# Reordered queue entries in two attentions, and scores handed over two at a time in the first

### What does this kernel compute?

```python
x = x + tanh(g_xattn[0]) * L0_xattn(layernorm(x), ctx, ctx, ...)   # 16 heads of 16, softmax over 512 "features"
x = x + tanh(g_ffn[0])   * L0_ffn(layernorm(x), ...)
x = x + tanh(g_xattn[1]) * L1_xattn(layernorm(x), ctx, ...)        # 32 query heads, 8 key groups, masked, 256 tokens
x = x + tanh(g_ffn[1])   * L1_ffn(layernorm(x), ...)
# attention, both layers: softmax(q k^T / sqrt(HD)) v, then an output projection
```

### Which lines change?

In the issue order of the DMAs, the shift row of the next batch's first half goes ahead of entries it used to stand behind (in the second attention ahead of the 12 stack DMAs and a query write; in the first ahead of a values store and a key write), and the load of the context moves to the middle of the step. In the first attention the items of TensorE are reordered so that the transposes of the maxima (`"s"`) come at slot 25 instead of 27, with the copy of the shift at slot 26 instead of 28; the score tile becomes one tile of two banks with one exponential of 1024 columns for both products. In the second attention GpSimd splits the keys before it normalises the previous batch's output (the input of the output projection).

```diff
@@ -69,8 +69,8 @@
     SCALE = float(HD) ** -0.5
     MATS = ("q", "k", "v", "m")
     ITEMS = [("q", 2, 0, (1, 3)), ("k", 2, 0, (5, 7)), ("s", 0, 1, (9,)), ("q", 2, 1, (11, 13)),
-             ("k", 2, 1, (15, 17)), ("v", 1, 0, (19,)), ("v", 1, 1, (21,)), ("m", -1, 0, (23, 25)),
-             ("s", 1, 0, (27,)), ("m", -1, 1, (29, 31))]
+             ("k", 2, 1, (15, 17)), ("v", 1, 0, (19,)), ("m", -1, 0, (21, 23)), ("s", 1, 0, (25,)),
+             ("v", 1, 1, (27,)), ("m", -1, 1, (29, 31))]
     stack_q, stack_k, od_dram, rec_dram = scratch
 
     with ExitStack() as ctx:
@@ -116,7 +116,7 @@
         on_hl = m.sb("on_hl", [P, 2, CH, N], F16)
         xr = m.sb("xr", [P, CH, N], F32)
 
-        ps_s = [m.ps(f"ps_s{e}", [P, N], F32) for e in range(2)]
+        ps_s = m.ps("ps_s", [P, 2, N], F32)
         ps_m = [m.ps(f"ps_m{i}", [P, 2, N], F32) for i in range(2)]
         ps_o = m.ps("ps_o", [P, N], F32)
         ps_x = m.ps("ps_x", [P, N], F32)
@@ -228,7 +228,7 @@
                 settle()
                 sp.wait_ge(s["kwr"], 16 * (t + 1))
                 settle()
-                until(sp, "p2", 2 * SLOTS * (b - 2) + (c + 1) * SLOTS)
+                until(sp, "p2", SLOTS * (b - 2) + (c + 1) * SLOTS // 2)
                 settle()
                 js = slice(PR * c, PR * c + PR)
                 for e in range(2):
@@ -327,20 +327,20 @@
                     swap(b + 2, "q", 1)
                 if has(b + 1) and not first:
                     stack(b + 1, 1, 1 - par)
+                if has(b + 3) and not (fixed(b) and b == -3):
+                    load_context(b + 3)
                 if has(b):
                     values_out(b, 1)
                 if has(b + 2):
                     swap(b + 2, "k", 1)
+                    stack(b + 2, 0, par)
                     write(b + 2, "q", 1)
-                    stack(b + 2, 0, par)
-                if has(b + 3) and not (fixed(b) and b == -3):
-                    load_context(b + 3)
+                if has(b + 1):
+                    shift_row(b + 1, 0, 1 - par)
+                if has(b):
+                    values_out(b, 2)
                 if has(b + 2):
                     write(b + 2, "k", 1)
-                if has(b):
-                    values_out(b, 2)
-                if has(b + 1):
-                    shift_row(b + 1, 0, 1 - par)
 
             steps(sp, step)
             store(B - 1)
@@ -424,16 +424,17 @@
                 j = 2 * g + pr
                 if t % (SLOTS // 2) == 0:
                     pe.wait_ge(s[f"shiftrow{j // PR}"], 32 * (b + 1))
+                until(pe, "ex", SLOTS * b + t)
                 for e in range(2):
-                    until(pe, "ex", 2 * SLOTS * b + 2 * t + e - 1)
                     at = slice(64 * e, 64 * e + ROWS + 1)
-                    nc.tensor.matmul(ps_s[e][:], kst[par][at, j, P * mc:P * mc + P], qst[par][at, j, :],
-                                     start=True, stop=True).then_inc(s["p2"], 1)
+                    last = nc.tensor.matmul(ps_s[:, e, :], kst[par][at, j, P * mc:P * mc + P], qst[par][at, j, :],
+                                            start=True, stop=True)
+                last.then_inc(s["p2"], 1)
 
             def values(b, k, par):
 
                 g, mc = k // NCH, k % NCH
-                pe.wait_ge(s["ex"], 2 * SLOTS * b + 4 * k + 4)
+                pe.wait_ge(s["ex"], SLOTS * b + 2 * k + 2)
                 if mc == 0:
                     until(pe, "odev", 4 * b + g)
                 for hl in range(4):
@@ -499,12 +500,11 @@
 
             def exponentials(b, t):
                 k, pr = t // 2, t % 2
+                act.wait_ge(s["p2"], SLOTS * b + t + 1)
                 if pr == 0:
                     until(act, "pv", GROUPS * b + k - 1)
-                for e in range(2):
-                    act.wait_ge(s["p2"], 2 * SLOTS * b + 2 * t + e + 1)
-                    nc.scalar.activation(pt[k % 2][:, 2 * pr + e, :], ps_s[e][:], ACT.Exp,
-                                         scale=SCALE).then_inc(s["ex"], 1)
+                nc.scalar.activation(pt[k % 2][:, 2 * pr:2 * pr + 2, :], ps_s[:], ACT.Exp,
+                                     scale=SCALE).then_inc(s["ex"], 1)
 
             def step(b, par):
                 for t in range(SLOTS):
@@ -530,7 +530,7 @@
                         normalise(b + 3, t - 22)
                     if t == 25 and has(b):
                         values_copy(b, 2)
-                    if t == 28 and has(b + 1):
+                    if t == 26 and has(b + 1):
                         shift_copy(b + 1, 0)
 
             steps(act, step)
@@ -617,9 +617,9 @@
                         reciprocals(b - 1)
                     if t == 14 and has(b + 3) and (not fixed(b) or b > -3):
                         moments(b + 3)
-                    if t in (19, 21) and has(b + 1):
-                        keep_v(b + 1, (t - 19) // 2, 1 - par)
-                    if t == 25 and has(b - 1):
+                    if t in (19, 27) and has(b + 1):
+                        keep_v(b + 1, (t - 19) // 8, 1 - par)
+                    if t == 23 and has(b - 1):
                         add_residual(b - 1, 0)
 
             steps(dve, step)
@@ -1941,20 +1941,21 @@
                     values_out(b, 0)
                 if has(b + 1) and not first:
                     stack(b + 1, 1, 1 - par)
+                if has(b + 3) and not (fixed(b) and b == -3):
+                    load_context(b + 3)
                 if has(b + 2):
                     write_k(b + 2)
                     write_q(b + 2, 0)
                 if has(b):
                     values_out(b, 1)
+                if has(b + 1):
+                    shift_row(b + 1, 0, 1 - par)
                 if has(b + 2):
                     stack(b + 2, 0, par)
-                    write_q(b + 2, 1)
                 if has(b):
                     values_out(b, 2)
-                if has(b + 1):
-                    shift_row(b + 1, 0, 1 - par)
-                if has(b + 3) and not (fixed(b) and b == -3):
-                    load_context(b + 3)
+                if has(b + 2):
+                    write_q(b + 2, 1)
 
             steps(sp, step)
             store(B - 1)
@@ -2343,11 +2344,12 @@
             def step(b, par):
                 if fixed(b) and b == 0:
                     pool.wait_ge(s["biased"], 2)
+                if has(b + 2):
+                    split_k(b + 2)
                 if has(b - 1):
                     normalise(b - 1)
                     bias_residual(b - 1)
                 if has(b + 2):
-                    split_k(b + 2)
                     split_q(b + 2, 0)
                 if has(b + 3):
                     deviation(b + 3)
```

### Where does the old version spend its time?

One profiled execution on the slowest core, in us unless ns is written; L12 is line 12 of the kernel. 1 busy time (PEld: TensorE's weight loads), 2 busy tenths in 40 slices (PEclk: granted clock), 3 DMA queues, 4 the chain that ended last, 5 costly groups with the idle time before them and its releaser, 6 DMA issues. The chain is left out here.

```text
span 3039.3 us, 52698 instructions
## 1 busy us (share of the span) xinstructions
PE 2416.7 (80%) x15697; PEld 957.9 (32%) x15768; DVE 2127.4 (70%) x4149; ACT 1694.7 (56%) x2466; POOL 1346.6 (44%) x1219
## 2 busy tenths in 40 slices
PE   3899999998996116999955888898988851499998
PEld 0222222222221113444423333333333210255554
DVE  3777778787782696888855666666656517688886
ACT  1577777776775356878832444444444320366665
POOL 6656667566621224555522224233232220366664
PEclk9899999999998558999977999898999975799999
DMA  3345455454432311222133333434433324212121
GB/s 117 108 135 147 144 151 140 141 157 133 136 114 75 119 56 53 62 66 67 54 101 81 111 115 108 120 109 120 121 105 111 95 75 173 67 63 62 62 62 49
DMA packets 271805, 310.23 MB, mean 102 GB/s; under 512 B 39664, under 2 KB 182704, under 8 KB 270384
## 3 DMA queue, kind: packets, MB, share of 16 engines
q1 hardware_dynamic: 271664, 308.59, 34.0%
HBM read 195.70 MB, written 95.42 MB: 96 GB/s over the span
## 5 line engine op out<-in xcount | busy, mean ns | idle before, releaser
L588 DVE TENSOR_REDUCE a_mx<-a_ps_m 128x2 f32<-128x1024 f32 x512 | 620.8, 1223 | 205.2 <-PE a_ps_m L416 203.7
L506 ACT ACTIVATE a_pt<-a_ps_s 128x512 f32<-128x512 f32 x1024 | 556.6, 598 | 234.0 <-PE a_ps_s L430 231.3
L2236 DVE CUSTOM_DVE_ANT_0 c_ps_m<-c_ps_m,c_hide 128x256 f32<-128x256 f32 x1024 | 403.3, 457 | 289.7 <-PE c_ps_m L2036 277.8
L2139 ACT ACTIVATE c_pt<-c_ps_s 128x1024 f32<-128x1024 f32 x256 | 262.0, 1023 | 376.6 <-PE c_ps_s L2053 376.2
L430 PE MATMUL a_ps_s<-a_qst,a_kst 49*128 49x512 f16 x1024 | 268.6, 398 | 64.8 <-DMA a_qst<-a_shift 46.3
L440 PE MATMUL a_ps_o<-a_pt,a_vt 128*32 128x512 f32 x2048 | 280.4, 620 | 0.9 <-ACT a_od L492 0.6
L416 PE MATMUL a_ps_m<-a_kst,a_qst 48*128 48x512 f16 x1024 | 239.3, 398 | 8.3 <-DVE a_mx L588 8.2
L1662 POOL TENSOR_TENSOR fint_it<-fint_g,fint_v 128x512 f32<-128x512 f32 x128 | 163.1, 1274 | 141.2 <-ACT fint_g L1503 106.6
L1282 POOL TENSOR_TENSOR fmx_it<-fmx_it,fmx_inv 128x2560 f32<-128x2560 f32 (+2 forms) x35 | 144.8, 4136 | 174.6 <-DVE fmx_inv L1220 174.6
L430 PEld LDWEIGHTS a_ps_s<-a_qst,a_kst 49*128 49x128 f16 x1024 | 72.5, 93 | 428.7 <-ACT a_pt L506 347.5
L2332 POOL TENSOR_TENSOR c_ob<-c_ob,c_rb 128x1024 f32<-128x1024 f32 x16 | 37.7, 2353 | 350.3 <-DMA c_rb<-c_recip 332.2
(11 more groups left out here) (220 smaller groups left out, 4891.6 us busy)
## 6 DMA issues: line engine op xcount, KB each, us to landing
a_values<-a_od SPq DMA_DIRECT2D x64, 256.0 KB, 2.6
c_values<-c_od SPq DMA_DIRECT2D x64, 256.0 KB, 2.2
a_qst<-a_stack_q SPq DMA_DIRECT2D x192, 64.0 KB, 2.8
a_kst<-a_stack_k SPq DMA_DIRECT2D x192, 64.0 KB, 2.8
c_qst<-c_stack_q SPq DMA_DIRECT2D x192, 64.0 KB, 2.3
a_x_t<-x SPq DMA_DIRECT2D x16, 512.0 KB, 5.7
a_c_t<-ctx SPq DMA_DIRECT2D x16, 512.0 KB, 4.5
a_swp_q<-a_raw_q SPq DMA_DIRECT2D x64, 128.0 KB, 2.1
```

The lines of the kernel that those rows point to most:

```text
L506: nc.scalar.activation(pt[k % 2][:, 2 * pr + e, :], ps_s[e][:], ACT.Exp, scale=SCALE).then_inc(s["ex"], 1)
L588: nc.vector.reduce_max(mx[:, qc, c, :, j % PR], ps_m[r % 2][:], axis=AX.X).then_inc(s["red"], 1)
L2139: nc.scalar.activation(pt[t % 2][:], ps_s[:].rearrange("p e (r n) -> p (e r) n", n=S), ACT.Exp, scale=SCALE).then_inc(s["ex"], 1)
L2236: last = nc.vector.tensor_tensor_reduce(at, at, hide[par][:, qc, :], 1.0, HIDE, ALU.add, ALU.max, mx[:, qc, c, e, j % PR:j % PR + 1])
```

### How long did it take before?

| what | before |
|---|---|
| median of three executions | 3041.09 us |
| profiled execution, its time / its span | 3041.12 us / 3039.3 us |
| first attention, roughly | 80 to 960 us of the span |
| second attention, roughly | 1600 to 2370 us of the span |
| PE busy, whole span | 2416.7 us (80%) |
| DVE / ACT / POOL busy | 2127.4 / 1694.7 / 1346.6 us |
| granted TensorE clock, mean | 0.898 |
| other ScalarE operations among the exponentials of one step, first attention | 12, of 0.57 to 0.73 us each |

### What did the forecast say?

The prediction took TensorE to set the pace in both attentions, stopping about once a step for the shift row. Gains of 105 us (second) and 40 us (first), less 5 us, gave 140 us net: 2901 us, range 2865 to 2975.

### What happened to the run time?

New time over old: 0.9513, so faster.

The changed kernel takes 2890.32 us (median of four executions, 2885.62 to 2898.26) beside 3039.24 us for the kernel before, which has a fourth execution here: a ratio of 0.9513, 95% interval 0.9487 to 0.9538. The profiled execution spans 2891.9 us, 147.4 us less than before. Executions of the kernel before, over all runs, lie between 3019.17 and 3053.63 us, so a difference of some 10 us between two such stretches is not settled.

The account below looks back on a forecast made before the run.

Parts of the forecast that it names:

- the shift row is ready early and only the queue delays it: Both attentions: the shift is ready early, its issue queued behind twelve stack issues, a query write or a key write.
- the two slots that were forecast: Both attentions: moved ahead in the queue, the shift row should land about two slots before it is needed.
- pairing is neutral: First attention: one score tile with one exponential is close to neutral, about 3.0 us for two slots against 3.10 us.
- The 5 us that the forecast took as lost: First attention: with one tile, twelve other ScalarE operations a step can push the scores; 5 us in all lost.
- 40 us were forecast from the idle time alone: First attention: 40 us gained from 46.3 us of idle TensorE, about 3 us for each of 16 steps.
- nothing from them: The earlier context load and key split only shorten GpSimd waits that TensorE does not see: no gain.
- 111 us in 700 us: Second attention: thirteen TensorE waits and five weight-load waits for the shift row, together 111 us in 700 us.
- The 7.4 us a step: Second attention: the 111 us of waits expressed per step, from which 110 to 120 us could be had.
- 105 us were forecast there: Second attention: 105 us gained, with nearly all waits for the shift row gone and the stack keeping several slots of slack.
- the forecast 140: Whole kernel: the net gain of 140 us, after taking 5 us as lost to pairing.
- The 0.18 us: First attention, kernel before: the second score product of a slot waits 0.18 us for an exponential.
- Its case for a slower kernel, 3060 us: Lost double buffer delays first attention 115 us, second's wait moves to the stack: near 3060 us; chance of slower 0.07.

### Why was the prediction right, and where a step of it failed?

The forecast was 2901 us, in a range of 2865 to 2975; the changed kernel took 2890.32 us.

The measured cause. Of the gain of 149 us some 90 us lie in the second attention, and nearly all of them come from the order of the DMA issues. An entry that waits holds up every entry behind it, and the shift row stood behind twelve stack DMAs and more: in one step it was written at 1999.53 us and issued at 2010.22 us, and TensorE stopped about once a step, 81.5 us in all. Moving that one entry in the second attention, in the kernel before, gave 41 us by the medians (45 by the ratio); putting it alone back in the changed kernel cost 59.6 us. The context load's new place is worth another 37.5 us in the second attention, and together with the key split on GpSimd 50 us; 41 and 50 us make up the 90. The first attention gave about 54 us (47.0 in its body, 7.1 at its start). Without the pairing its body went from 852.0 to 794.4 us: TensorE's idle time fell from 62.6 to 25.3 us and its busy time from 789.4 to 769.1 us for the same 4960 instructions, with the granted clock up from 0.97 to 1.00.

Right: the shift row is ready early and only the queue delays it. In the second attention it lay ready for 9.5 us and more in 13 of the 16 steps. After the change TensorE's waits for it in that attention's body are 0.5 us instead of 81.5, and there are none in the first attention. In one step it is issued at 1997.55 us and used at 2004.92 us; with the 3.0 us that lay between issue and use in the kernel before, it has some 4.4 us to spare, an estimate, near the two slots that were forecast (a slot takes 2.53 us there). The stacks, which moved back, make TensorE wait nowhere in the two bodies.

Right: pairing is neutral. Alone it gave a ratio of 1.0011 (0.9994 to 1.0027), and the changed kernel without it took 2887.38 us against 2890.32. With pairing TensorE is less busy (745.4 instead of 789.4 us in the first attention's body of the kernel before, at a granted clock of 0.97 in both), but it waits longer for the exponential, which can no longer overlap the scores. The 5 us that the forecast took as lost stood on no row, and no run shows them.

Too small for the first attention: 40 us were forecast from the idle time alone, and about 54 us measured. What was left out is that a stop also costs clock, in the busy time given above. Which part is the shift row's place in the queue and which the earlier slot of its transposes was not separated by a run. The trace of the kernel before bears on it: each stop there is as long as the row's delay in the queue, 3.2 us beside 3.1 in the step shown and within 0.2 us in eight steps. So the queue alone accounts for the stops, and the earlier slot adds slack; this is argued from the trace.

Wrong: "nothing from them" of the earlier context load and key split. The step took for granted that a wait of GpSimd costs nothing when TensorE is not seen waiting for it. With both put back the changed kernel took 2940.78 us, 50 us more. What the forecast missed is a ring through the DMA queue and GpSimd, 49.95 us long in one step: key write, stacks, values store, its landing, gather, reciprocals, normalising, key split, next key write. While TensorE stopped for the shift row, with a step of about 53.5 us, this ring had time. Once the stop is gone, the ring is the limit, and the stop turns into a wait for the output projection's input: 50.2 us with the shift row moved alone, 30.8 us in the full change, 8.1 us before. The context load lay in the ring twice over, as an entry of the queue and as a 512 KB transfer just ahead of the values store that the gather waits for: the queue's waits for that landing are 62.8 us with the load at the end of the step and 39.0 us with it mid-step, the key split being in its old place in both. The key split, by contrast, brought 13 us at most by the medians, and that is not settled.

The Trainium skill, page "Trainium Kernel Development and Optimization", section "Key Constraints", says that DMAs issued by SyncE, ScalarE and GpSimd all run on the same 16 DMA engines and interleave. Here one queue issues them all. The trace fits with a sharing of the engines, without showing how they are shared: the values store that the gather waits for landed in a median of 4.7 us with the context load issued 0.6 to 1.9 us ahead of it in most steps, and in 2.95 us with the load more than 20 us ahead.

Wrong in size: the stops of the second attention were put at 111 us in 700 us, by adding the waits of the matmuls and of the weight loads. Both show the same stops (1959.95 and 1959.96 us), so the idle time to be had was the matmuls' 87.6 us. (The 7.4 us a step divide the 111 us by 15 steps; 700 us hold 13 of them.) What filled part of the gap was a term that the forecast left out: behind 14 of the second attention's 15 stops TensorE runs at a lower granted clock (0.50 instead of 1.00 in the 3.1 us behind one of them). In the second attention's body its busy time fell by 18.5 us for the same 5678 instructions, with the granted clock up from 0.92 to 0.97. So 105 us were forecast there and 79.9 measured in the body, about 90 with the attention's start. The total of 149 us came close to the forecast 140 partly by luck: 15 us too much in the second attention, 14 us too little in the first.

Two smaller readings of the forecast do not hold either. The 0.18 us that it gives as a wait of the second score product is a wait of its weight load. Its case for a slower kernel, 3060 us, does not add up from its terms: 115 us lost and nothing gained are 3156 us, and still 3116 us with the 40 us of the first attention.

### What carries over to other kernels?

In a queue that issues in program order, put an entry that is ready and needed soon ahead of long bursts, and look for the engine that waits for it rather than for the one that is busy. Before counting a removed stop as a gain, follow the ring that takes over when it is gone: issue, landing, gather, elementwise engine, next issue; any entry in that ring costs its issue and what its bytes do to the landing behind it. Do not add the waits of matmuls and of their weight loads before looking whether they end at the same time: here all five did, and they were the same stops.

### What did the runs show of the hardware?

In the second attention a stop costs more than its idle time. This is the slot after one of the stops in the kernel before (start us, us, instruction):

```profile
2013.20 0.61 PE L2050 MATMUL c_ps_s<-c_qst,c_kst 49*128 49x512 f16 x2 [5.85 <-DMA c_qst<-c_shift]
2013.75 1.03 PE L2053 MATMUL c_ps_s<-c_hideT,c_ident_b 128*128 128x512 bf16 x2
...
2016.26 1.02 PE L1972 MATMUL c_ps_x<-c_w_v,c_c_hl 128*128 128x128 f16 x12
2017.22 0.39 PE L2050 MATMUL c_ps_s<-c_qst,c_kst 49*128 49x512 f16 x2
```

The same slot in the kernel after, where there is no stop:

```profile
2004.92 0.39 PE L2051 MATMUL c_ps_s<-c_qst,c_kst 49*128 49x512 f16 x2 [0.22 <-ACT c_pt L2140]
2005.24 0.61 PE L2054 MATMUL c_ps_s<-c_hideT,c_ident_b 128*128 128x512 bf16 x2
...
2006.67 0.84 PE L1973 MATMUL c_ps_x<-c_w_v,c_c_hl 128*128 128x128 f16 x12
2007.45 0.39 PE L2051 MATMUL c_ps_s<-c_qst,c_kst 49*128 49x512 f16 x2
```

It takes 4.02 us after a stop of 5.85 us and 2.53 us without one, 1.5 us more. The granted clock is 0.50 in the 3.1 us behind the stop (the 1.2 GHz level) and 1.00 in the whole slot without one (the 2.4 GHz level). The first score line takes 0.60 or 0.61 us behind 14 of the 15 stops of the second attention; the exception is a stop of 1.15 us.

The Trainium skill, page "TensorE: Matmul & The Clock Gate", section "HAM oscillation — how this bites in real kernels", tells of a kernel in which each wait for a DMA drops TensorE's clock, so that the work behind the wait starts cold. The trace agrees, with a first matmul line of 0.61 us behind the stop and 0.39 us without it.

The last 256 KB values store of a step landed in a median of 2.1 us in the kernel before, where the output store (512 KB) was issued some 4 us and the context load (512 KB) some 5 us ahead of it. It took 2.95 us after the change, with the output store 0.6 us ahead and the context load more than 20 us ahead, and 4.7 us with the output store 0.6 us and the context load 0.6 to 1.9 us ahead in most steps, at the end of the step.
